# Encoder products over 192 inputs: split 96 + 96 against 128 + 64 with paired row tiles

### What is the reference?

```python
def layer(h, p):
    q = (h @ wq + bq_).reshape(b_, l_, H, HD)     # D = 192, H = 12, HD = 16
    k = (h @ wk + bk_).reshape(b_, l_, H, HD)
    v = (h @ wv + bv_).reshape(b_, l_, H, HD)
    w = jax.nn.softmax(SCALE * jnp.einsum('blhd,bmhd->bhlm', q, k), axis=-1)
    o = jnp.einsum('bhlm,bmhd->blhd', w, v).reshape(b_, l_, d_)
    h = _ln(r + (o @ wo + bo_), g1, be1)
    ff = jax.nn.gelu(h @ w1 + bf1) @ w2 + bf2     # F = 768
    return _ln(h + ff, g2, be2)
```

### What does the change do?

The first 128 inputs of a product become one matmul over 128 rows. The last 64 are stored twice, in partitions 0 to 63 and 64 to 127, and the 64-row matmuls of two result groups (two column halves of k or q, two token tiles of v, two tiles of the output projection, two chunks of the first feed-forward product) follow each other directly, one on the lower and one on the upper 64 rows of the array. ACT writes the second part twice, so three activations stand where two stood. ACT now runs all six gelus of a period and then its four exponentials, and the preloading of the Exp table is gone. On PE all of the first feed-forward product comes before the scores, two tiles of the second one before the first product with the probabilities, and both halves of the output projection at the end, after the transposes of the next input (t2). DVE takes the feed-forward sums one place earlier.

```diff
...
-            plan += [(n, k, c) for n, _, c in QKV_AT if mine]
+            plan += [(n, k, c) for n in "kq" for c in range(2) if mine]
             plan += [("t1", f, m) for m in range(2) if p]
             plan += [("v", k, u) for u in range(2) if mine]
             plan += [("f", f, m) for m in range(FC) if p]
             plan += [("g", f, t) for t in range(HT) if p]
-            plan += [("ot", k, 0), ("o", k, 0), ("o", k, 1), ("ot", k, 1)] if mine else []
+            plan += [("ot", k, 0)] if mine else []
             plan += [("t2", f + 2, m) for m in range(2) if p and f + 2 < NJ]
-            plan += [("o", k, 2), ("o", k, 3)] if mine else []
+            plan += [("ot", k, 1)] + [("o", k, t) for t in range(HT)] if mine else []
...
+        def low_rows(n):
+            return slice(n * (D - P), (n + 1) * (D - P))
...
                 m = use[2]
                 ring.wait_full(act, use)
-                nc.scalar.activation(dst[:, m, :], ring.bank(use)[0:HD2, :], ACT.Identity, bias=cols[:, m + 2:m + 3], scale=cols[:, m:m + 1]).then_inc(done, 1)
-                act.wait_ge(done, 2 * use[1] + m + 1)
+                if m == 0:
+                    nc.scalar.activation(dst[:, 0, :], ring.bank(use)[:, :], ACT.Identity, bias=cols[:, 2:3], scale=cols[:, 0:1]).then_inc(done, 1)
+                else:
+                    for half_ in range(2):
+                        nc.scalar.activation(dst[low_rows(half_), 1, :], ring.bank(use)[low_rows(0), :], ACT.Identity, bias=cols[low_rows(0), 3:4],
+                                             scale=cols[low_rows(0), 1:2]).then_inc(done, 1)
+                act.wait_ge(done, 3 * use[1] + 1 + 2 * m)
...
                 ring.wait_full(act, use)
-                for c in range(2):
-                    nc.scalar.activation(oT[:, c, u * 2 * P:(u + 1) * 2 * P], ring.bank(use)[0:HD2, c * 2 * P:(c + 1) * 2 * P], ACT.Identity,
-                                         bias=c_b[k // 2 % 2][:, c:c + 1]).then_inc(oT_ready, 1)
-                act.wait_ge(oT_ready, 4 * k + 2 * u + 2)
+                at = slice(u * 2 * P, (u + 1) * 2 * P)
+                nc.scalar.activation(oT[:, 0, at], ring.bank(use)[:, 0:2 * P], ACT.Identity, bias=c_b[k // 2 % 2][:, 0:1]).then_inc(oT_ready, 1)
+                for half_ in range(2):
+                    nc.scalar.activation(oT[low_rows(half_), 1, at], ring.bank(use)[low_rows(0), 2 * P:4 * P], ACT.Identity,
+                                         bias=c_b[k // 2 % 2][low_rows(0), 1:2]).then_inc(oT_ready, 1)
+                act.wait_ge(oT_ready, 6 * k + 3 * u + 3)
...
-                    nc.scalar.preload_act_table(ACT.Exp)
...
                 if f >= 0:
-                    for m in range(FC // 2):
+                    for m in range(FC):
                         gelu(f, m)
                 if k < NJ:
                     for t in range(HT):
                         exponent(k, t)
-                if f >= 0:
-                    for m in range(FC // 2, FC):
-                        gelu(f, m)
-                if k < NJ:
                     attended(k, 0)
-                    attended(k, 1)
                 if f >= 0 and f + 2 < NJ:
                     weights_in(act, f + 2)
                     for m in range(2):
                         gain(("t2", f + 2, m), hT[:, f % 2, :, :], c_n[(f + 2) // 2 % 2], hT_ready)
+                if k < NJ:
+                    attended(k, 1)
...
             def qk(k):
                 weights_in(pe, k)
-                pe.wait_ge(hT_ready, 2 * (k + 1))
-                for name, first, c in QKV_AT:
-                    use = (name, k, c)
-                    ring.wait_free(pe, use)
-                    for j in range(2):
-                        mm = nc.tensor.matmul(ring.bank(use)[0:HD2, :], w_qkv[k // 2 % 2][:, j, first + c * HD2:first + (c + 1) * HD2], hT[:, k % 2, j, :],
-                                              start=(j == 0), stop=(j == 1))
-                    mm.then_inc(ring.full(use), 1)
+                pe.wait_ge(hT_ready, 3 * (k + 1))
+                for name, first in (("k", D), ("q", 0)):
+                    for c in range(2):
+                        use = (name, k, c)
+                        ring.wait_free(pe, use)
+                        nc.tensor.matmul(ring.bank(use)[0:HD2, :], w_qkv[k // 2 % 2][:, 0, first + c * HD2:first + (c + 1) * HD2], hT[:, k % 2, 0, :],
+                                         start=True, stop=False)
+                    for c in range(2):
+                        use, at = (name, k, c), low_rows(c)
+                        nc.tensor.matmul(ring.bank(use)[0:HD2, :], w_qkv[k // 2 % 2][at, 1, first + c * HD2:first + (c + 1) * HD2], hT[at, k % 2, 1, :],
+                                         start=False, stop=True).then_inc(ring.full(use), 1)
 
             def values(k):
                 for u in range(2):
-                    use = ("v", k, u)
-                    ring.wait_free(pe, use)
-                    for t in range(2 * u, 2 * u + 2):
-                        for j in range(2):
-                            mm = nc.tensor.matmul(ring.bank(use)[:, (t % 2) * D:(t % 2 + 1) * D], hT[:, k % 2, j, t * P:(t + 1) * P],
-                                                  w_qkv[k // 2 % 2][:, j, 2 * D:3 * D], start=(j == 0), stop=(j == 1))
-                    mm.then_inc(ring.full(use), 1)
+                    ring.wait_free(pe, ("v", k, u))
+                for i in range(2):
+                    for u in range(2):
+                        t = 2 * u + i
+                        nc.tensor.matmul(ring.bank(("v", k, u))[:, i * D:(i + 1) * D], hT[:, k % 2, 0, t * P:(t + 1) * P],
+                                         w_qkv[k // 2 % 2][:, 0, 2 * D:3 * D], start=True, stop=False)
+                    for u in range(2):
+                        t, at = 2 * u + i, low_rows(u)
+                        mm = nc.tensor.matmul(ring.bank(("v", k, u))[:, i * D:(i + 1) * D], hT[at, k % 2, 1, t * P:(t + 1) * P],
+                                              w_qkv[k // 2 % 2][at, 1, 2 * D:3 * D], start=False, stop=True)
...
-            def out_proj(k, t):
-                use = ("o", k, t)
-                ring.wait_free(pe, use)
-                pe.wait_ge(oT_ready, 4 * k + 2 * (t // 2) + 2)
-                for j in range(2):
-                    mm = nc.tensor.matmul(ring.bank(use)[:, 0:D], oT[:, j, t * P:(t + 1) * P], w_o[k // 2 % 2][:, j, :], start=(j == 0), stop=(j == 1))
-                mm.then_inc(ring.full(use), 1)
-
-            def ffn_in(f, m):
-                use = ("f", f, m)
-                ring.wait_free(pe, use)
-                if m == 0:
-                    pe.wait_ge(h1T_ready, 2 * (f + 1))
-                for j in range(2):
-                    mm = nc.tensor.matmul(ring.bank(use)[:, :], w_1[f // 2 % 2][:, j, m * P:(m + 1) * P], h1T[:, j, :], start=(j == 0), stop=(j == 1))
-                mm.then_inc(ring.full(use), 1)
+            def out_proj(k, u):
+                pe.wait_ge(oT_ready, 6 * k + 3 * u + 3)
+                for t in (2 * u, 2 * u + 1):
+                    use = ("o", k, t)
+                    ring.wait_free(pe, use)
+                    nc.tensor.matmul(ring.bank(use)[:, 0:D], oT[:, 0, t * P:(t + 1) * P], w_o[k // 2 % 2][:, 0, :], start=True, stop=False)
+                for t in (2 * u, 2 * u + 1):
+                    use, at = ("o", k, t), low_rows(t % 2)
+                    nc.tensor.matmul(ring.bank(use)[:, 0:D], oT[at, 1, t * P:(t + 1) * P], w_o[k // 2 % 2][at, 1, :],
+                                     start=False, stop=True).then_inc(ring.full(use), 1)
+
+            def ffn_in(f, u):
+                if u == 0:
+                    pe.wait_ge(h1T_ready, 3 * (f + 1))
+                for m in (2 * u, 2 * u + 1):
+                    use = ("f", f, m)
+                    ring.wait_free(pe, use)
+                    nc.tensor.matmul(ring.bank(use)[:, :], w_1[f // 2 % 2][:, 0, m * P:(m + 1) * P], h1T[:, 0, :], start=True, stop=False)
+                for m in (2 * u, 2 * u + 1):
+                    use, at = ("f", f, m), low_rows(m % 2)
+                    nc.tensor.matmul(ring.bank(use)[:, :], w_1[f // 2 % 2][at, 1, m * P:(m + 1) * P], h1T[at, 1, :],
+                                     start=False, stop=True).then_inc(ring.full(use), 1)
...
                 if not first:
-                    for m in range(FC // 2):
-                        ffn_in(f, m)
+                    for u in range(FC // 2):
+                        ffn_in(f, u)
                 if not last:
                     for t in range(HT):
                         scores(k, t)
                 if not first:
-                    for m in range(FC // 2, FC):
-                        ffn_in(f, m)
-                for t in range(HT - 1):
-                    if not last:
-                        pv(k, t)
-                    if not first:
-                        ffn_out(f, t)
+                    ffn_out(f, 0)
+                    ffn_out(f, 1)
```

(83 more changed lines are left out.)

### Where does the old version spend its time?

One profiled execution on the slowest core, in us unless ns is written; L12 is line 12 of the kernel. 1 busy time (PEld: TensorE's weight loads), 2 busy tenths in 40 slices (PEclk: granted clock), 3 DMA queues, 4 the chain that ended last, 5 costly groups with the idle time before them and its releaser, 6 DMA issues. The chain is left out here.

```text
span 2742.4 us, 30918 instructions
## 1 busy us (share of the span) xinstructions
PE 2188.2 (80%) x10340; PEld 1410.9 (51%) x10340; DVE 1553.6 (57%) x2609; ACT 918.0 (33%) x1568; POOL 753.3 (27%) x598
## 2 busy tenths in 40 slices
PE   6845745667463999998768999999999999997396
PEld 5722212222122566666645767667676767665275
DVE  3759789697885211111134667666676767665332
ACT  3033332333320311110005465554646455552010
POOL 0015253152532000000013344343535344342101
PEclk9977868778685999998687999999999999998598
DMA  5000000000002477774111011100111011100494
GB/s 163 1 26 0 0 0 0 0 0 0 0 0 72 126 221 219 217 218 128 37 36 35 1 36 36 36 26 10 36 35 36 1 36 36 36 1 1 133 256 144
DMA packets 56922, 164.00 MB, mean 60 GB/s; under 512 B 13430, under 2 KB 30058, under 8 KB 56074
## 3 DMA queue, kind: packets, MB, share of 16 engines
q1 hardware_dynamic: 56042, 160.97, 20.6%
q0 software_dynamic: 768, 1.57, 0.2%
HBM read 153.27 MB, written 9.24 MB: 59 GB/s over the span
## 5 line engine op out<-in xcount | busy, mean ns | idle before, releaser
L629 PE MATMUL mam_y<-s_mam_hc,s_kept_ident 128*128 128x512 f32 x384 | 252.6, 813 | 185.0 <-DVE s_mam_hc L734 185.0
L726 DVE TENSOR_TENSOR_SCAN s_mam_state<-s_mam_da,s_mam_dbu 128x1536 f32<-128x1536 f32 x64 | 328.5, 5138 | 34.2 <-POOL s_mam_dbu L480 29.1
L480 POOL TENSOR_TENSOR s_mam_dbu<-s_mam_dtu,s_mam_b 128x1536 f32<-128x1536 f32 x64 | 240.0, 3757 | 354.6 <-ACT s_mam_b L552 277.4
L1579 PE MATMUL enc_g<-s_enc_h1T,s_enc_w 96*128 96x512 f32 x576 | 259.9, 602 | 1.0 <-ACT s_enc_h1T L1408 1.0
L629 PEld LDWEIGHTS mam_y<-s_mam_hc,s_kept_ident 128*128 128x128 f32 x384 | 92.9, 257 | 319.0 <-DVE s_mam_hc L734 218.4
L1363 POOL TENSOR_TENSOR s_enc_var<-s_enc_var,s_enc_neg_half 128x2 f32<-128x2 f32 x96 | 67.4, 703 | 633.9 <-DVE s_enc_var L1698 633.9
L1589 PE MATMUL enc_g<-s_enc_w,s_enc_gT 128*128 128x192 f32 x1152 | 203.0, 330 | 15.9 <-ACT s_enc_gT L1450 15.9
L1589 PEld LDWEIGHTS enc_g<-s_enc_w,s_enc_gT 128*128 128x128 f32 x1152 | 185.6, 190 | 19.2 <-issue 19.2
L1515 PE MATMUL enc_g<-s_enc_hT,s_enc_w_qkv 96*96 96x512 f32 x384 | 173.5, 606 | 16.6 <-ACT s_enc_hT L1408 13.6
L1579 PEld LDWEIGHTS enc_g<-s_enc_h1T,s_enc_w 96*128 96x128 f32 x576 | 107.9, 192 | 125.2 <-issue 125.2
L1358 POOL TENSOR_SCALAR s_enc_kbd<-s_enc_kT,s_kept_head_rows 96x512 f32<-96x512 f32 x96 | 166.0, 1742 | 12.3 <-ACT s_enc_kT L1416 12.3
(11 more groups left out here) (309 smaller groups left out, 3897.3 us busy)
## 6 DMA issues: line engine op xcount, KB each, us to landing
s_ffn_w<-ffn_w SPq DMA_DIRECT2D x128, 576.0 KB, 3.9
s_enc_w<-enc_w SPq DMA_DIRECT2D x24, 576.0 KB, 8.5
s_moe_wi<-moe_wi SPq DMA_DIRECT2D x23, 576.0 KB, 5.8
s_moe_wo<-moe_wo SPq DMA_DIRECT2D x23, 576.0 KB, 6.0
s_tok_x<-x_grid SPq DMA_DIRECT2D x6, 1296.0 KB, 12.1
s_enc_rows<-enc_rows SPq DMA_DIRECT2D x12, 576.0 KB, 6.6
s_enc_w_qkv<-enc_w_qkv SPq DMA_DIRECT2D x12, 432.0 KB, 3.5
ffn_y_scratch<-s_ffn_y SPq DMA_DIRECT2D x64, 48.0 KB, 3.4
```

The source lines that it names most:

```text
L480: nc.gpsimd.tensor_tensor(dbu[j][:, :, :], dtu[:, :, :], b_sb[j][:, :].unsqueeze(1).broadcast_to([P, CI, HTOK]), ALU.mult).then_inc(dbu_re ...
L629: mm = nc.tensor.matmul(y_bank[c][:, :], kept.ident[:, :], hc[j][:, c, :], start=first, stop=last)
L726: nc.vector.tensor_tensor_scan(state[j][:, :, :].rearrange("p c t -> p (c t)"), da[j][:, :, :].rearrange("p c t -> p (c t)"), dbu[j][:, :, ...
L1579: mm = nc.tensor.matmul(ring.bank(use)[:, :], w_1[f // 2 % 2][:, j, m * P:(m + 1) * P], h1T[:, j, :], start=(j == 0), stop=(j == 1))
```

### What were the times without the change?

| | before |
|---|---|
| median of three executions | 2746.8 us (2745.49 to 2746.95) |
| the profiled execution | 2744.14 us, span 2742.4 us |
| PE busy | 2188.2 us (80% of the span) |
| DVE busy | 1553.6 us (57%) |
| ACT busy | 918.0 us (33%) |
| POOL busy | 753.3 us (27%) |

### What was expected?

TensorE, busy 42.17 of 44.02 us a period, was taken as the bound. Tail +3 us, head -1 us and gelu wait -0.65 us made some 1.4 us a period, times 24 about +33 us: 2780 us, within 2732 to 2815.

### Faster or slower?

The kernel now needs 2.9% more time.

| | before | after |
|---|---|---|
| median | 2746.88 us (2745.49 to 2747.85) | 2825.68 us (2823.69 to 2831.88) |
| ratio | | 1.0291, 95% interval 1.0273 to 1.0309 |
| span of the profiled execution | 2742.4 us | 2825.5 us |
| a period of the encoder | 44.02 us | 47.85 us |

What follows compares the result with a forecast made beforehand.

Steps and rivals of the forecast that it cites:

- the head: Start of a period: PE waits 3 us at the fourth feed-forward chunk, reaching the second product only about 1 us earlier.
- the tail: End of a period: about 2 us idle before t2, about 2 us before the last output projections; grows by about 3 us.
- The term for the saved work: TensorE's 192-input products: paired row tiles save a quarter, nearly 6 us a period, perhaps 5 after filling and draining.
- the gelu wait in the middle: A short TensorE wait for gelu, 0.65 us a period, was to go with the new order.
- The sign of the forecast: Whole kernel: slower, chance 0.69, against faster 0.25 and same 0.06.

### Why was the prediction wrong?

The direction was right and the size was not: 33 us were forecast, 79 us measured (2825.68 us against 2746.88 us, ratio 1.0291). A period has three parts below: the head, from the first k product to the second feed-forward product; the middle; and the tail, from the last product with the probabilities to the next k product. The tail begins with t2, the transposes of the next input.

- **The main cause.** The 128 + 64 split makes ACT write the 64-row part twice, so three activations stand where two stood, on ACT's chain at the end of each period; TensorE there waits 1.97 us for the output projection's second half instead of 0.69 us, on top of 1.41 us for t2, and its clock then falls. With the duplicate activations of that place left out the kernel took 2766.4 us: they and the clock fall that they bring cost 59 us, of a loss of 79 us. The new order, run with the old 96 + 96 products, took 2772.5 us, 24 us more than before, about the 20 us that are left. In a period of 47.85 us against 44.02 us the parts are 0.93 us for the order (44.95 us when it stands alone), 1.67 us for the clock (what most periods gained from useless matmuls in the wait) and about 1.2 us for the longer wait itself (0.77 and 0.47 us, the lengths of the two added activations); they add up to 3.8 us.
- **The step that failed: the head.** The prediction had TensorE wait 3 us there for ACT's value copies and still reach the second feed-forward product about 1 us earlier than before, which takes some 4 us of saved work in the head. With the same work ahead of it, it came 1.27 us later (26.14 against 24.87 us). That is 2.27 of the 2.5 us by which the forecast of a period, 1.35 us more, fell short of the 3.83 us measured. Most of it is the clock, which the prediction left out: a term for what the two waits of the tail do to the work behind them was missing. The first k products took 3.35 us instead of 1.96 us, the granted clock being 0.50 of full, and since everything ACT does in the head starts from k, the delay stayed. With the wait filled by useless matmuls the head was 24.73 us, 1.41 us shorter. The rest is the saved work: even at full clock the head was only 0.14 us shorter than before, since the wait of 1.50 us met a saving of 1.8 us, not 4 us (the head with nothing in its way, 22.95 us, against 24.71 us in the new order with the old products).
- **The term for the saved work was too large.** It put 6 us a period, 5 after fills and drains. TensorE was busy for 40.08 us of a period with row tiles and without the duplicates, against 42.02 us with the order alone: 1.9 us. Two feed-forward chunks went from 3.50 to 2.98 us, two k or q halves from 3.46 to 2.92 us, and two value or output tiles of 192 columns from 1.30 and 1.35 us to about 1.37 us, that is not at all. The 64-row pair itself overlaps fully (1.06 us for two matmuls). The Trainium skill says under TensorEngine Tiling (Array Packing), Key Properties, that changing the tiling mode drains TensorE; the trace agrees in kind, with 2.98 us where three quarters of 3.50 would be 2.63 us. That the drain is all of that difference was not tried.
- **Where the saved work went.** Behind ACT's value copies. The fourth feed-forward chunk needs the bank that the last copy frees. Before, that copy was done 4.7 us ahead of it, since the scores stood between. In the new order the scores come later; with the old products TensorE still waits nowhere for the copies, and its own work makes the head 24.71 us long. With the row tiles it is there too early and waits 1.50 us, half of the 3 us forecast, and the head is 24.73 us. With the duplicate activations of the tail gone the kernel was still 0.8% slower than before; with half of the value copies gone as well it took 2738.1 us, 0.3% faster than before (ratio 0.9968, interval 0.9954 to 0.9981), and the head shortened from 24.73 to 22.95 us.
- **The tail** was right: 3 us more were forecast, with waits of about 2 and 2 us; 3.34 us came, with waits of 1.41 and 1.97 us. The 0.65 us of the gelu wait in the middle went as forecast (0.78 us). The sign of the forecast came from the tail.

That TensorE was busy for 42.17 of 44.02 us before suggested that its work was the limit, and in the head it was. But ACT's value copies were only as far behind as the old order left room, and the new order and the shorter work both took from that room.

### What carries over to other kernels?

Before counting saved matmul time, follow the evacuations: a split that makes a second engine write a part twice costs a whole instruction there, however few rows it has (0.77 us for 64 rows of 512 columns, 0.78 us for 128), and a busy share of 96% doesn't say that the next engine is far behind. Price idle time on TensorE twice, once as the wait and once as the slower work behind it. When two groups are paired on row tiles, both results come late and both banks are needed early (at full clock ACT's first work on k began 3.02 us after the k products with pairs and 1.92 us without, and the value products waited 0.41 us for the second bank); see what waits for the first of them.

### What did the runs show of the hardware?

- Here the clock fell behind idle times that are each short. Waits of 1.41 and 1.97 us with 2.7 us of work between them, mostly transposes and narrow products, brought the granted clock to 0.50 in the k products of nearly every period; with the second wait at 0.68 us those products ran at full clock in all of them. Of TensorE: Matmul & The Clock Gate, Part 1, the Trainium skill has it that "the default state is throttled, and activity releases the throttle"; the trace agrees, with 0.50 behind the waits and 1.00 again in the 64-row k products that follow.
- Whether the same idle time makes the clock fall can change from period to period. With the old order at the tail, waits of 0.54 and 1.25 us left the first k products at 1.93 us in most periods and took them to 3.3 to 3.6 us in four. With waits of about 1.4 to 1.6 and 0.68 us the clock fell behind the first of them in 4 of 22 periods when the duplicates of the tail were left out, and in 12 of 22 when half of the value copies were left out as well.
- Row tiles of 64 rows saved 0.52 to 0.54 us for a group of four matmuls of 512 columns, and nothing for one of 192 columns.
